# Expert rows turned inside the first product, an attention start in halves, and gate logits on GpSimd and VectorE

### Which function is being tuned?

```python
x = L0_attn_x
x = x + _L0_attn_ref(_layernorm(x), ...)
x = x + _L0_ffn_ref(_layernorm(x), L0_ffn_Wr, L0_ffn_W1, L0_ffn_W2)      # experts()
x = x + _L1_attn_ref(_layernorm(x), ...)                                  # attention_layer()
x = x + _L1_ffn_ref(_layernorm(x), gate_w, gate_b, w1, b1, w2, b2)        # gate in attention_layer()

# _L0_ffn_ref, per expert, over the rows that were sent to it
h = relu(einsum('ecd,edf->ecf', ein, W1))
eout = einsum('ecf,efd->ecd', h, W2)
# _L1_attn_ref: 16 heads of 64
attn = softmax(scores, axis=2)      # over the queries
out = concat @ l_w.T + l_b
# _L1_ffn_ref: the gate
logits = tokens @ gate_w + gate_b
expert_idx = argmax(softmax(logits))
```

### What was edited?

Three parts. In `experts`, `rowsT` gets two buffers, and the next expert's row blocks 0 to 3 are turned behind blocks 5, 7, 9 and 11 of the first product; block 4 stays between the products. At the start of the attention, x comes in four transfers, and statistics, root, normalisation and transposes go by halves, with a first square root of ScalarE ahead of the data. The gate's logits of the first three batches leave TensorE and ScalarE: GpSimd multiplies each normalised tile (128 x 256) by the gate's weights (copied to all partitions, 128 x 2048), folds the 256 summands in three additions to 32, and VectorE sums those; the routing moves from pair 5 to 6. The gate of the last batch stays as it was. `CT` goes from two buffers to one.

```diff
+    turn_at = {} if biased else {2 * j + 5: j for j in range(nrow - 1)}
...
-        rowsT = sb("rowsT", [P, KD, cap])
+        rowsT = sb("rowsT", [P, 2, KD, cap])
...
+            def turned(e, j):
+                dve.wait_ge(rT_ps, e * nrow + j + 1)
+                if e >= 2:
+                    dve.wait_ge(h_ps, (e - 1) * NB)
+                dve.tensor_copy(rowsT[:, e % 2, :, j * rp:(j + 1) * rp],
+                                bank[j % 2][:, 0:KD * rp].rearrange("p (k t) -> p k t", k=KD)).then_inc(rT_ok, 1)
...
+                        if e + 1 < E_N and n in turn_at:
+                            turned(e + 1, turn_at[n])
...
+            def turn_row(e, j):
+                pe.wait_ge(rN_ok, e * nrow + j + 1)
+                if e * nrow + j >= 2:
+                    pe.wait_ge(rT_ok, e * nrow + j - 1)
+                for k in range(KD):
+                    last = pe.transpose(bank[j % 2][:, k * rp:(k + 1) * rp],
+                                        rowsN[:, j, k * P:(k + 1) * P], ident[0:rp, 0:rp])
+                last.then_inc(rT_ps, 1)
...
+                    if e + 1 < E_N and n in turn_at:
+                        turn_row(e + 1, turn_at[n])
+                for j in range(nrow if e + 1 < E_N else 0):
+                    if j not in turn_at.values():
+                        turn_row(e + 1, j)
...
-    TURN, STATS, NORM = 5, 3, 4
-    M_STATS, M_NORM, M_TURN, M_ROUTE = 1, 2, 3, 5
+    TURN, STATS, NORM = 6, 3, 5
+    M_STATS, M_NORM, M_GATE, M_ROUTE = 1, 2, 3, 6
+    PARTS = 32
...
-        CT = sb("CT", [P, 2, HP, S])
+        CT = sb("CT", [P, HP, S])
+        gate = sb("gate", [P, D, E_N])
+        parts = sb("parts", [P, D, E_N])
...
+        def gated(g):
+
+            n, t = g // TB, g % TB
+            i = (n % HP - M_GATE) * TB + t
+            return (n // HP - 1, i // 2) if n >= HP and 0 <= i < 2 * TB and i % 2 == 1 else None
...
-            sp.dma_start(x_ln[:], x_t[0]).then_inc(x_in, 16)
+            for i in range(4):
+                sp.dma_start(x_ln[:, 2 * i:2 * i + 2], x_t[0][:, 2 * i:2 * i + 2]).then_inc(first_in[i], 16)
...
+            sp.dma_start(gate[:].rearrange("p d e -> p (d e)"),
+                         Wr.rearrange("d e -> (d e)").unsqueeze(0).broadcast_to([P, D * E_N])).then_inc(gate_in, 16)
...
+            folds = [0]
+
+            def fold(ins):
+                folds[0] += 1
+                ins.then_inc(folded, 1)
+                pool.wait_ge(folded, folds[0])
+
+            def gate_tile(b, t):
+                at = TB * b + t
+                if at == 0:
+                    pool.wait_ge(gate_in, 64)
+                pool.wait_ge(xm_ok, at + 1)
+                since(pool, summed, at)
+                pool.tensor_tensor(parts[:], xn[:, t].unsqueeze(2).broadcast_to([P, D, E_N]), gate[:],
+                                   ALU.mult).then_inc(gate_ok, 1)
+                pool.wait_ge(gate_ok, at + 1)
+                n = D // 2
+                while n >= PARTS:
+                    fold(pool.tensor_tensor(parts[:, 0:n], parts[:, 0:n], parts[:, n:2 * n], ALU.add))
+                    n //= 2
...
+                    for t in range(TB):
+                        gate_tile(b - 1, t)
...
+            act.activation(warm[:], eps[:], ACT.Sqrt)
+            for first in (0, TB // 2):
+                root(0, first, TB // 2)
+                for j in range(first, first + TB // 2):
+                    keep_turned(0, j, bank[j][:, 0:KD * P])
...
-                since(dve, mt_ps, TB * (b - 1))
+                since(dve, gate_ok, TB * (b - 1))
...
+            def sum_logits(b, t):
+                at = TB * b + t
+                folds = (D // PARTS).bit_length() - 1
+                dve.wait_ge(folded, folds * (at + 1))
+                dve.tensor_reduce(logit[:, t], parts[:, 0:PARTS].rearrange("p d e -> p e d"), AX.X, ALU.add
+                                  ).then_inc(summed, 1)
+
+            def add_bias(b):
+                dve.wait_ge(summed, TB * (b + 1))
+                step(dve.tensor_tensor(logit[:], logit[:], bias_r[:].unsqueeze(1).broadcast_to([P, TB, E_N]), ALU.add))
...
-            for j in range(TB):
+            half = TB // 2
+            for j in range(half + 1):
                 statistics(0, j)
-            inverse_root(0)
-            for j in range(TB):
+            inverse_root(1, 0, half)
+            for j in range(half):
+                normalise(0, j)
+            for j in range(half + 1, TB):
+                statistics(0, j)
+            inverse_root(2, half, half)
+            for j in range(half, TB):
                 normalise(0, j)
...
-                if m_logits:
-                    dve.wait_ge(lg_ps, TB * m_logits[0] + m_logits[1] + 1)
                 if m_count is not None:
                     dve.wait_ge(cn_ps, m_count + 1)
                 if n + 1 < NP:
                     keep_values(n + 1, t, spare(g)[:, 1, 0:P])
                 if output:
                     add_residual(output[0], output[1], output_tiles(g), spare(g)[:, 1, P:P + D])
-                if m_logits:
-                    keep_logits(*m_logits, 1, spare(g)[:, 1, M_COLS:M_COLS + E_N])
+                if gated(g):
+                    sum_logits(*gated(g))
...
-                    if m_turned:
-                        pe.wait_ge(mt_ok, TB * m_turned[0] + m_turned[1] + 1)
-                    if m_logit:
-                        pe.wait_ge(lg_ok, TB * m_logit[0] + m_logit[1] + 1)
-                    if m_count is not None:
-                        pe.wait_ge(cn_ok, m_count + 1)
+                    if counted(g - 2) is not None:
+                        pe.wait_ge(cn_ok, counted(g - 2) + 1)
                 else:
                     pe.wait_ge(v_ok, TB)
                     pe.wait_ge(qk_ok, TB)
@@ -1899,7 +1946,7 @@
             def side_work(g):
                 n, t = g // TB, g % TB
                 turned, made = side(g)
-                m_turned, m_logit, m_count = routing(g)
+                m_count = counted(g)
                 if n + 1 == NP and not made:
                     return
                 pe.wait_ge(e_ok, 2 * g + 2)
@@ -1908,15 +1955,11 @@
                     chunk(n + 1, t, spare(g)[:, 0, 0:CH]).then_inc(qk_ps, 1)
                     if turned:
                         turn(*turned, spare(g)[:, 0, CH:CH + KD * P])
-                    if m_turned:
-                        m_turn(*m_turned, spare(g)[:, 0, CH:CH + KD * P])
...
-                if m_logit:
-                    m_logits(*m_logit, spare(g)[:, 1, M_COLS:M_COLS + E_N])
...
-            for j in range(TB):
+            half = TB // 2
+            for j in range(half):
                 turn(0, j, bank[j][:, 0:KD * P])
             pe.wait_ge(wqk_in, 32)
             for i in range(TB):
-                pe.wait_ge(xT_ok, TB)
+                if i == 2:
+                    for j in range(half, TB):
+                        turn(0, j, bank[j][:, 0:KD * P])
+                pe.wait_ge(xT_ok, max(2 * (i % 4) + 2, i + 1) if i < 4 else TB)
                 chunk(0, i, bank[i][:, 0:CH]).then_inc(qk_ps, 1)
```

More of the change, by code:

```diff
@@ L1029, in normalise_row @@
                                   ALU.subtract, ALU.mult).then_inc(rN_ok, 1)
[L1031 to L1037, removed]
+            def turned(e, j):
[4 more added lines that the diff above has]
+                                bank[j % 2][:, 0:KD * rp].rearrange("p (k t) -> p k t", k=KD)).then_inc(rT_ok, 1)
             for j in range(nrow):
                 normalise_row(0, j)
-            turned(0)
+            for j in range(nrow):
+                turned(0, j)
             for e in range(E_N):
@@ L1054, in _ @@
                             normalise_row(e + 1, todo.pop(0))
+                        if e + 1 < E_N and n in turn_at:
+                            turned(e + 1, turn_at[n])
                 for j in todo:
                     normalise_row(e + 1, j)
-                if e + 1 < E_N:
-                    turned(e + 1)
+                for j in range(nrow if e + 1 < E_N else 0):
+                    if j not in turn_at.values():
+                        turned(e + 1, j)
                 for j in range(nrow):
@@ L1068, in _ @@
         def _(pe):
[L1069 to L1079, removed]
+            def turn_row(e, j):
[6 more added lines that the diff above has]
+                last.then_inc(rT_ps, 1)
+            for j in range(nrow):
+                turn_row(0, j)
             for e in range(E_N):
@@ L1092, in _ @@
                         product = pe.matmul(bank[2 + n % 4][:, 0:half], w1[u][:, k, f * P:(f + 1) * P],
-                                            rowsT[:, k, q * half:(q + 1) * half],
+                                            rowsT[:, e % 2, k, q * half:(q + 1) * half],
                                             start=(k == 0), stop=(k == KD - 1))
                     product.then_inc(h_ps, 1)
-                if e + 1 < E_N:
-                    turn_rows(e + 1)
```

(90 more changed lines are left out.)

### Where does the old version spend its time?

How to read it: one execution, slowest core, us unless ns; L and a number is a source line. 1 busy time by engine, 2 the same in 40 slices (tenths; PEclk the granted TensorE clock), 3 DMA queues, 4 the chain that set the end, 5 groups by cost and what they waited for, 6 DMA issues and landing times.

```text
span 2984.9 us, 75805 instructions
## 1 busy us (share of the span) xinstructions
PE 2836.4 (95%) x32180; PEld 1818.0 (61%) x32180; DVE 1670.7 (56%) x3922; ACT 1169.5 (39%) x2019; POOL 470.0 (16%) x331
## 2 busy tenths in 40 slices
PE   6999999999999499996999999999999999999978
PEld 5787878777777377774444454544545445454458
DVE  4676767676666222223566546665466654656532
ACT  3343434333433100003555535555355553555422
POOL 1333333334433301110000000000000000000012
PEclk9999999999999799998999999999999999999979
DMA  4333332323332322204000001000010000000214
GB/s 122 75 71 78 67 65 48 64 49 70 60 67 49 124 80 89 88 17 115 1 1 1 1 1 43 1 8 6 1 43 1 5 2 1 29 1 2 71 44 162
DMA packets 356991, 135.79 MB, mean 45 GB/s; under 512 B 286553, under 2 KB 344772, under 8 KB 356656
## 3 DMA queue, kind: packets, MB, share of 16 engines
q1 hardware_dynamic: 337776, 98.85, 14.8%
q10 hardware_dynamic: 13120, 20.97, 2.1%
q0 software_dynamic: 5760, 11.12, 1.1%
HBM read 79.58 MB, written 55.28 MB: 45 GB/s over the span
## 4 chain that ended last, share of the span: by engine, by line
PE 53%; DVE 1%; DMA 0%; ACT 0%; issue 0%; POOLq 0%; POOL 0%; DVEq 0%; ACTq 0%
PE at_ring L1894 17%; PE at_mix L1931 16%; PE at_ring L1850 9%; PE at_ring L1857 4%; PE at_ring L1863 4%; PE m_bank L1264 1%; PE m_bank L1276 1%; PE at_ring L1836 0%; PE at_ring L1829 0%; PE at_ring L1823 0%; DMA at_x_ln<-x 0%; PE m_bank L1250 0%; ACT m_hid L1189 0%; DVE at_row L1631 0%; DVE at_bn L1590 0%
## 5 line engine op out<-in xcount | busy, mean ns | idle before, releaser
L1514 ACT ACTIVATE at_E<-at_ring,at_ntop 128x1024 f32<-128x1024 f32 x512 | 571.0, 1115 | 722.4 <-DVE at_ntop L1613 722.3
L1613 DVE TENSOR_REDUCE at_ntop<-at_ring 128x1 f32<-128x1024 f32 x512 | 603.1, 1220 | 245.4 <-PE at_ring L1894 245.4
L1894 PE MATMUL at_ring<-m_rows,at_K 64*128 64x512 f32 x2048 | 510.3, 617 | 3.0 <-ACT at_E L1514 2.6
L1931 PE MATMUL at_mix<-at_E,at_Vs 128*64 128x512 f32 x2048 | 495.9, 605 | 0.0
L1894 PEld LDWEIGHTS at_ring<-m_rows,at_K 64*128 64x128 f32 x2048 | 176.7, 186 | 331.1 <-issue 167.4
L1850 PEld LDWEIGHTS at_ring<-m_w,m_w 128*128 128x128 f32 x1016 | 174.3, 191 | 203.7 <-issue 189.7
L1850 PE MATMUL at_ring<-m_w,m_w 128*128 128x256 f32 x1016 | 288.3, 407 | 0.6 <-ACT m_w L1496 0.6
L1931 PEld LDWEIGHTS at_mix<-at_E,at_Vs 128*64 128x64 f32 x2048 | 124.2, 136 | 181.2 <-issue 156.8
L1620 DVE RECIPROCAL at_rsum<-at_esum 128x2 f32<-128x2 f32 x256 | 42.2, 165 | 273.2 <-ACT at_E L1514 268.9
L486 ACT ACTIVATE dl_Y<-dl_low 128x1024 f32<-128x1024 f32 x32 | 32.8, 1025 | 348.9 <-PE dl_low L786 348.9
L1857 PEld LDWEIGHTS at_ring<-m_w,m_w 128*128 128x128 f32 x1016 | 148.8, 191 | 10.4
(11 more groups left out here) (222 smaller groups left out, 4052.8 us busy)
## 6 DMA issues: line engine op xcount, KB each, us to landing
dl_g_blocks<-dl_G SPq DMA_DIRECT2D x64, 256.0 KB, 4.0
m_w<-L_ffn_W ACTq DMA_DIRECT2D x10, 1024.0 KB, 6.4
m_w<-L_ffn_w ACTq DMA_DIRECT2D x10, 1024.0 KB, 6.4
dl_t_blocks<-dl_TB SPq DMA_DIRECT2D x32, 256.0 KB, 2.2
slots<-dl_empty SPq DMA_DIRECT2D x25, 260.0 KB, 2.9
m_w<-L_ffn_W SPq DMA_DIRECT2D x6, 1024.0 KB, 10.2
m_w<-L_ffn_w SPq DMA_DIRECT2D x6, 1024.0 KB, 9.4
m_rows<-slots SPq DMA_DIRECT2D x8, 650.0 KB, 4.2
```

Of the source, the lines that this page charges most:

```text
L1514: act.activation(E[:, i], ring[(2 * g + h) % 3][:].rearrange("p i s -> p (i s)"), ACT.Exp, bias=ntop[:, i:i + 1], accum_out=esum[:, i:i + ...
L1613: dve.tensor_reduce(ntop[:, i:i + 1], ring[(2 * g + h) % 3][:].rearrange("p i s -> p (i s)"), AX.X, ALU.max, negate=True).then_inc(ntop_ok, 1)
L1894: last = pe.matmul(ring[(2 * g + h) % 3][:, q], K[HEAD[h], n % 2, t * P:(t + 1) * P], Q[HEAD[h], n % 2, q * 512:(q + 1) * 512], start=True ...
L1931: last = pe.matmul(mix[HEAD[h], q], Vs[:, i], E[:, i, q * 512:(q + 1) * 512], start=(t == 0), stop=(t == TB - 1))
```

### How fast was the old version?

| what | before |
|---|---|
| time, median of 3 (lowest, highest) | 2991.15 us (2988.02, 2993.56) |
| the profiled execution's own time | 2986.71 us |
| its span in the profile | 2984.9 us |
| mean granted TensorE clock | 0.978 of full speed |
| TensorE busy | 2836.4 us (95%) |
| VectorE, ScalarE, GpSimd busy | 1670.7, 1169.5, 470.0 us (56%, 39%, 16%) |
| chain that ended last, TensorE | 53% of the span, of it at_ring L1894 17% and at_mix L1931 16% |

### Did it help?

The edit hardly moved the run time (+0.43%).

The changed kernel takes 3003.45 us (median of 5 runs, 3002.64 to 3007.21) against 2990.89 us before (median of 5, 2988.02 to 2993.56). The ratio is 1.0043, with a 95% interval of 1.0032 to 1.0054: slower by 12.6 us, where 23 us less was forecast. One of the 19 runs of the kernel before that the experiments are compared with was a slow one (4783 us, at a mean granted clock of 0.555 of full speed), and it stands in no ratio.

What follows compares the result with a forecast made beforehand. The prediction took TensorE to bound all three places, with VectorE and ScalarE waiting for it in the attention's loop. Gains of 13.6 (gate) + 6 (experts) + 3.5 (start) = 23 us gave 2968 us, between 2960 and 2982 us 8 times in 10.

Steps and rivals of the forecast that it cites:

- The gate costs the loop about 4.5 us a batch: Attention's loop: gate transposes and logits lengthen pairs on TensorE by 3.9 + 0.65 us; moving three batches gives 13.6 us.
- GpSimd must keep up: Gate on GpSimd: estimated 8.5 us a tile, about 10 with handovers and sum, against VectorE's sum every 10.6 us.
- The way named for a slower result: GpSimd's multiplication or handovers slower, 14 us a tile: VectorE blocks, 21 cycles lose 3.4 us each, 3040 us.
- Experts: 6 us.: Experts: TensorE's 6.7 us of waits for copies of turned rows get covered between first-product blocks; counted 6 us.
- Start: 3.5 us.: Attention's start: table load, statistics wait and part of transfer leave TensorE's 19.5 us idle, about 4.5 us; counted 3.5.
- The delay of those weights: Attention's start: added transfer issues delay the projections' weights, cutting the gain from about 4.5 to 3.5 us.
- The context copies with one buffer instead of two: Attention's loop: they cost nothing, as the output products that read them stand ahead of the next copy.

### Why was the prediction wrong: a scaling that waits for GpSimd?

The change made the kernel slower, 3003.45 against 2990.89 us (ratio 1.0043, 95% interval 1.0032 to 1.0054). The main cause: GpSimd's new multiplication of 2048 elements (3.75 us) holds up VectorE's scaling of the attention values. Of two scalings of 64 elements, 0.42 us together otherwise, the first takes 2.62 to 2.89 us and ends 0.05 us behind the multiplication in every one of 24 tiles, and each tile lengthens the attention's loop by 1.44 us (3 x 11.55 / 24). With nothing changed but the scaling's form, one that also writes the sum of its output (the accumulator form) and takes 0.28 us beside GpSimd as without it, the kernel took 2972.3 us, 31 us less than the changed kernel. The same form in the kernel before made no difference (ratio 1.0001). With the multiplication cut in four, which bounds the wait by a short instruction, it took 2975.0 us.

In the kernel with the accumulator form another `tensor_scalar` stayed plain, and three of its instructions that began under a GpSimd addition still took 1.87 to 1.88 us instead of 0.41 us.

The Trainium skill, page "SBUF — State Buffer", section "Who interferes with whom", states that VectorE and GpSimd share a pair of ports as an exclusive lock held for a whole instruction, and that VectorE takes it in modes with two ports, which a `tensor_scalar` can enter, though not in the form that also writes out its accumulator. The two runs with the accumulator form agree, with 281 ns as the longest of 512 scalings instead of 2894 ns. The same section says that a VectorE instruction with at most one SBUF input outside the two-port modes doesn't contend; the reciprocal at 0.17 us under a running multiplication agrees. The traces show who waits and until when; the ports themselves are in no trace.

Point by point:

- "The gate costs the loop about 4.5 us a batch, and three batches give 13.6 us back." The size of what TensorE sheds was right: with the accumulator form the gate pairs take 42.32 us, like pairs without a gate, where the three had an excess of 4.54 us before. What failed is that giving it back costs nothing elsewhere: in the changed kernel the excess is 11.55 us, so the term came out as a loss of 7.0 us a batch, 21 us in all.
- "GpSimd must keep up; 10 us a tile against 10.6 us; that fits, barely." This is the step that failed, by its question rather than by its figure. GpSimd was faster than estimated: in the run with the accumulator form it idles 13.5 us over six tiles, 2.25 us of each cycle of 10.6 us, so a tile takes 8.3 us. But the step asked only whether GpSimd ends in time, and not what VectorE may run meanwhile. In the changed kernel the multiplication lies over a scaling in each of 24 tiles, and the scaling, with TensorE behind it, waits for its end.
- The way named for a slower result, a GpSimd at 14 us a tile that would block VectorE on the folded parts and give 3040 us, had the right engines and the wrong mechanism. No such wait is in the trace; GpSimd waits for VectorE instead (172.7 us).
- "Experts: 6 us." TensorE's waits for copies of turned rows fell from 6.7 to 0.8 us as forecast, but its waits for the last hidden block rose from 0.7 to 3.9 us (a likely reason, not tested: between the products lie the transposes of one block instead of five, and these had covered it). The stretch from first product to last got 4.4 us shorter, from 295.9 to 291.5 us.
- "Start: 3.5 us." TensorE's wait for the first tile fell by 5 us, from 19.5 to 14.4 us in the kernel with the gate left on TensorE, and a wait of 6.2 us for the weights of K came in its place. The delay of those weights had been named, its size taken too small: the stretch up to the first scores got 0.5 to 1.0 us shorter in the four profiled kernels that have this start. Another 1.65 us came where the forecast had no term: in the two profiled kernels with the old start the granted clock falls to 0.50 (1.2 GHz) in the second step of the loop, behind an idle time of TensorE of 2.64 us, and the step takes 6.94 us, and in the four with the new one it stays at 1.00 behind the same idle time; the step then takes 5.29 us where no scaling waits in it. So the start gave 2.1 to 2.7 us of the 3.5 us. Why the clock stays up was not tested.
- The context copies with one buffer instead of two cost nothing, as forecast: with the accumulator form, pairs take 42.32 us with one buffer as before with two.
- The experts' part and the start's without the gate change took 2986.5 us (ratio 0.9982, 0.9973 to 0.9992), 5 us of the 9.5 us forecast for them. The gate part alone, with the one-buffered copies, so costs 3003.5 - 2986.5 = 17 us, where the loop reads 22 us longer than with the gate on TensorE in the traces, 21 us of it in the gate pairs; the profiled executions lie a few us apart in code that nobody changed (1049.8 to 1056.7 us up to the experts).

The trace of the kernel before held the warning. GpSimd's addition of 2048 elements meets the value scaling there three times, at 1810.9, 2183.8 and 2556.7 us (815, 752 and 709 ns for one scaling). The first of them:

```profile
1807.12 4.54 POOL L1479 TENSOR_TENSOR at_row<-at_row,at_b_o 128x2048 f32<-128x2048 f32 x1 [419.58 <-DMA at_row<-x]
...
1810.70 0.17 DVE L1620 RECIPROCAL at_rsum<-at_esum 128x2 f32<-128x2 f32 x1 [0.85 <-ACT at_E L1514]
1810.90 0.98 DVE L1624 TENSOR_SCALAR at_Vs<-at_V,at_rsum 128x64 f32<-128x64 f32 x2
```

The two scalings take 0.98 instead of 0.42 us and end at 1811.88 us, 0.22 us behind the addition. In its view by tile the group stands with 241/253/815 ns for least, median and most. A mean of 255 ns hid it; the maximum of a fixed-size instruction would have shown it. How much a tile loses depends on where the multiplication falls, which the trace of the kernel before doesn't show: a scaling that comes 0.9 us into a multiplication of 3.75 us loses 2.6 us.

### What carries over to other kernels?

Before work goes to GpSimd, ask what VectorE runs meanwhile: in this kernel its plain SBUF-to-SBUF `tensor_scalar` waited for the end of whatever `tensor_tensor` GpSimd was running (52 scalings in the changed kernel took 0.34 to 2.89 us under one, and none ended before it), while a maximum from PSUM, batch statistics and the form with an accumulator did not. Two cheap ways out were worth 28 to 31 us each here: another form of the blocked instruction, or GpSimd's work in pieces short enough for the wait to hide in the step. In a trace, look at the longest and not the mean duration of an instruction of fixed size, and compare its end with the end of GpSimd's instruction.

### What did the runs show of the hardware that was not expected?

The blocked scaling has no wait in the trace: it stands as one long busy instruction (2894 ns against a median of 254), so VectorE's busy time grew by 66.6 us in that group although its work didn't change. Not every GpSimd instruction holds the scaling up until it ends: under an indirect transfer of 0.97 us in the kernel before (2013.23 us) one ran in 0.24 us and ended 0.59 us before the transfer. GpSimd's multiplication with an operand repeated along the innermost axis was the faster of its two instructions over 2048 elements, 3.76 against 4.53 us; they differ in the other operand's layout and the operation as well, so the cause is open. The accumulator form costs 278 ns and an 83 ns read of the sum against 254 ns for the plain one, and the loop doesn't notice.
